# A two-layer graph network: unbounded scatters, a shorter tile plan, rows of layer 1 stored at once, visits counted ahead

## What was changed

Scatters have no bound any more: an edge that isn't its node's last is sent to a row of its own behind the table. The plan of tiles is one step shorter (51 steps for 52), and in its last steps ScalarE squares a tile before it keeps the product of the tile before, and sends the last products itself; the left tiles do likewise. The rows of the last tile are loaded ahead of the left ones. Products are kept one tile further on in `xw_table` (the target index has a tile added), and tile 0 takes those that are not wanted. The first two stored steps of layer 1 are stored right behind their gathers. The visits are counted before the first tile and not behind each of the first seven.

```diff
-STORE_LAG = 1
+AT_ONCE = 2
-PLAN = STEPS + SETTLE
+PLAN = STEPS + SETTLE - 1
-    delta_table = nc.dram_tensor("delta_table", (N_PAD, FEAT), F32, kind="Internal").ap()
+    delta_table = nc.dram_tensor("delta_table", (N_PAD + P * COLS, FEAT), F32, kind="Internal").ap()
...
             first_delta(STEPS - 1, c0_last_out)
+            sp.dma_start(xw_table[tile_rows(0), :].rearrange("(p c) f -> p c f", p=P), c0_tile[:]).then_inc(c0_last_out, 16)
...
-            for i in range(PLAN - STORED, TURNED - 1):
-                xw_store(i)
+            sp.wait_ge(y_ready, 2 * (TURNED - 1))
+            for parts in (slice(0, EVEN_PARTS), slice(EVEN_PARTS, LAST_PARTS)):
+                sp.dma_start(x_in[1][parts], last_rows(x, parts)).then_inc(last_in, 16)
             for g in range(GROUPS - RD, GROUPS):
                 sp.wait_ge(scattered[g % RD], landed(g, RD))
-            sp.wait_ge(y_ready, 2 * (PLAN - FIRST))
-            sp.wait_ge(c0_last_out, 16)
+            sp.wait_ge(c0_last_out, 32)
+            sp.dma_start(d_in[1], delta_table[tile_rows(STEPS - 1), :].rearrange("(p c) f -> p c f", p=P)).then_inc(last_in, 16)
+            sp.wait_ge(y_ready, 2 * TURNED)
...
-            sp.dma_start(d_in[1], delta_table[tile_rows(STEPS - 1), :].rearrange("(p c) f -> p c f", p=P)).then_inc(last_in, 16)
-            for parts in (slice(0, EVEN_PARTS), slice(EVEN_PARTS, LAST_PARTS)):
-                sp.dma_start(x_in[1][parts], last_rows(x, parts)).then_inc(last_in, 16)
...
-            def scatter(source, table, top, at, ready):
+            def scatter(source, table, at, ready):
                 pool.indirect_dma_start(out=table, in_=source, in_offset=None,
-                                        out_offset=bass.IndirectOffsetOnAxis(ap=at, axis=0),
-                                        bounds_check=top, oob_is_err=False).then_inc(ready, 16)
+                                        out_offset=bass.IndirectOffsetOnAxis(ap=at, axis=0)).then_inc(ready, 16)
...
-            for s in range(STEPS + STORE_LAG):
-                if s < STEPS:
-                    l1_gather(s)
-                if s >= STORE_LAG:
-                    l1_keep(s - STORE_LAG)
+            for s in range(STEPS):
+                l1_gather(s)
+                if s < AT_ONCE:
+                    l1_keep(s)
+                elif s > AT_ONCE:
+                    l1_keep(s - 1)
+            l1_keep(STEPS - 1)
...
             act.activation(ids[:, :, :, 0], dst_i ... ACT.Copy,
+                           bias=float(TILE)).then_inc(pair_ids, 1)
...
+            def xw_send(i):
+                act.wait_ge(xw_kept, i + 1)
+                kept = act.value_load(keep[0:1, FIRST + i:FIRST + i + 1], min_val=0, max_val=STEPS - 1)
+                act.dma_start(xw_table[tile_rows(kept), :].rearrange("(p c) f -> p c f", p=P), xw).then_inc(xw_out, 16)
...
             def l0_act(s, tile=None):
...
+                if s >= STEPS:
+                    if tile is not None:
+                        tile_square(i)
+                        tile_deviation(i)
+                    xw_keep(i - 1)
+                    xw_send(i - 1)
+                    if tile is not None:
+                        tile_keep(i, tile)
+                    return
...
-            def left_finish(i):
+            def left_finish(i, tile_before):
                 act.activation(std_warm[:], eps[:], ACT.Sqrt)
...
                 act.activation(ystd[:], yvar[:], ACT.Sqrt, bias=eps[:, 0:1], scale=1.0 / FEAT).then_inc(left_act, 1)
+                xw_keep(i + (TURNED - 1))
+                act.wait_ge(xw_kept, i + TURNED)
+                act.dma_start(xw_table[tile_rows(tile_before), :].rearrange("(p c) f -> p c f", p=P), xw).then_inc(xw_out, 16)
                 act.wait_ge(left_dve, (i + 1) * LD + L_DONE)
...
-            dve.scalar_tensor_tensor(out=row_f[:], in0=ends[:], scalar=SKIP, in1=skip[:],
-                                     op0=ALU.mult, op1=ALU.add).then_inc(tables, 1)
+            dve.copy_predicated(out=skip[:], mask=ends[:], data=dump).then_inc(tables, 1)
...
-            first_rows = slice(PER + 1, PER * STEPS, PER)
+            first_rows = slice(PER + 1, PER * (STEPS - 1), PER)
...
+            for k in range(BCOLS):
+                visits_below(k)
+            then(dve.tensor_scalar(visit_block[:], visit_block[:], BLOCKS - 1.0, None, ALU.min))
+            dve.tensor_copy(visit_block_i[:], visit_block[:]).then_inc(visit_block_ready, 1)
+
             l1_rel(0)
...
-                if t < BCOLS:
-                    visits_below(t)
-                if t == BCOLS:
-                    then(dve.tensor_scalar(visit_block[:], visit_block[:], BLOCKS - 1.0, None, ALU.min))
-                    dve.tensor_copy(visit_block_i[:], visit_block[:]).then_inc(visit_block_ready, 1)
```

More of the change, by code:

```diff
@@ L49 @@
 PAD = 2.0 ** 120
-SKIP = 262144.0
 TILES = COLS // P
@@ L115 @@
 L_SQUARED, L_STD = range(1, 3)
-C_PAIR, C_PART, C_BLOCK, C_VISIT, C_X1, C_LANES = range(1, 7)
+C_PAIR, C_PART, C_BLOCK, C_VISIT, C_DUMP, C_X1, C_LANES = range(1, 8)
 LD, LA = L_DONE, L_STD
@@ L170, in gnn_kernel @@
         same = sb("same", [P, COLS])
-        ends = sb("ends", [P, COLS])
+        ends = sb("ends", [P, COLS], I32)
         floor_f = sb("floor_f", [P, COLS])
@@ L179, in gnn_kernel @@
         skip = sb("skip", [P, COLS])
-        row_f = sb("row_f", [P, COLS])
         one = sb("one", [P, 1])
@@ L283, in gnn_kernel @@
         y, ysq, x1 = (carve((2 * RT + k) * at, TROWS) for k in range(3))
-        assert RT == 2 and SP_WINDOWS % BATCH == 0
+        assert RT == 2 and TURNED % RT == 1 and SP_WINDOWS % BATCH == 0
         xsum = sb("xsum", [P, TROWS])
@@ L305, in gnn_kernel @@
         xw = carve(at_win + at, TROWS)
+        dump_i, dump = spare[:, at_win:at_win + COLS].bitcast(I32), spare[:, at_win + COLS:at_win + 2 * COLS]
         z_out = [c0_tile, z_out1]
@@ L520, in xw_store @@
                 sp.wait_ge(xw_kept, i + 1)
-                tile = sp.value_load(keep[0:1, FIRST + i:FIRST + i + 1], min_val=0, max_val=STEPS)
+                tile = sp.value_load(keep[0:1, FIRST + i:FIRST + i + 1], min_val=0, max_val=STEPS - 1)
                 sp.dma_start(xw_table[tile_rows(tile), :].rearrange("(p c) f -> p c f", p=P), xw).then_inc(xw_out, 16)
@@ L650, in _ @@
             pool.wait_ge(pairs_out, 16)
+            pool.iota(dump_i, pattern=[[1, COLS]], base=N_PAD, channel_multiplier=COLS).then_inc(counters, 1)
             pool.memset(x1, 0.0).then_inc(counters, 1)
@@ L672, in l0_scatter @@
                 for t in range(TILES):
-                    scatter(delta[g % RD][:, t, :], delta_table, N_PAD - 1, row_idx[:, g, t:t + 1], scattered[g % RD])
+                    scatter(delta[g % RD][:, t, :], delta_table, row_idx[:, g, t:t + 1], scattered[g % RD])
             pool.wait_ge(idx_kept, 1)
@@ L681, in _ @@
             need_c0 = pool.value_load(c0_need[:], min_val=1, max_val=C0_PAIRS)
-            pool.wait_ge(c0_last_out, 16)
+            pool.wait_ge(c0_last_out, 32)
             pool.sem_inc(pool_stands, 1)
@@ L739, in _ @@
             ids = pair_tile[0:EDGE_PARTS, :, DST:PAIR_ROW].rearrange("p q (t w) -> p q t w", t=2)
-            act.activation(ids[:, :, :, 0],
-                           dst_i[0:EDGE_PARTS, :].rearrange("p (q t) -> p q t", t=2), ACT.Copy).then_inc(pair_ids, 1)
+            act.activation(ids[:, :, :, 0], dst_i[0:EDGE_PARTS, :].rearrange("p (q t) -> p q t", t=2), ACT.Copy,
+                           bias=float(TILE)).then_inc(pair_ids, 1)
             act.wait_ge(src_coded, 1)
@@ L822, in l0_act @@
                     turns_keep(i - 1)
-                if s < STEPS and tile is not None:
+                if s >= STEPS:
[7 more added lines that the diff above has]
+                    return
+                if tile is not None:
                     tile_centre(i, 0)
@@ L826, in l0_act @@
                     xw_keep(i - 1)
[L827 to L831, removed]
+                l0_inverse(s * PER + 1)
+                if tile is not None:
+                    tile_centre(i, 1)
+                l0_hidden(s, 0, s == 0)
                 if tile is not None:
                     tile_square(i)
[L834 to L837, removed]
+                if s + 1 < STEPS:
+                    l0_inverse(s * PER + 2)
+                l0_hidden(s, 1, s == 0)
                 if tile is not None:
                     tile_deviation(i)
+                if i - 1 >= PLAN - STORED:
+                    xw_send(i - 1)
+                if tile is not None:
                     tile_keep(i, tile)
@@ L860, in _, with left_rows @@
                     act.sem_inc(x1_out, 16)
-            def left_finish(i):
+            def left_rows(tile):
+                return nc.s_assert_within(tile, 0, STEPS - 2, skip_runtime_bounds_check_because="done + left is STEPS - 1")
+            def left_finish(i, tile_before):
                 act.activation(std_warm[:], eps[:], ACT.Sqrt)
@@ L867, in left_finish @@
```

(28 more changed lines are left out.)

## The computation

```python
# layer 0: row = src
seg_sum  = segment_sum(edge_attr, row);  cnt = segment_sum(ones, row)
seg_max  = where(cnt > 0, segment_max(edge_attr, row), 0)
seg_mean = seg_sum / maximum(cnt, 1)
h     = concatenate([seg_sum, seg_max, seg_mean, u[0]], axis=1)
delta = relu(h @ W1 + b1) @ W2 + b2
x = layernorm(x + delta)
# layer 1: row = src, col = dst
aggr = segment_sum(x[col], row)
out  = layernorm(x + relu(aggr @ W.T + b))
```

## Where the time went without the edit

| what | value |
|---|---|
| time, median of 3 | 1874.42 us (1874.35 to 1875.33) |
| the profiled execution's own time | 1875.46 us |
| its span | 1873.5 us |
| VectorE (DVE) busy | 1367.0 us, 73% |
| GpSimd (POOL) busy | 1209.0 us, 65% |
| TensorE (PE) busy | 1067.3 us, 57% |
| ScalarE (ACT) busy | 670.3 us, 36% |

### Profiler output for the unedited kernel

How to read it: one execution, slowest core, us unless ns; L and a number is a source line. 1 busy time by engine, 2 the same in 40 slices (tenths; PEclk the granted TensorE clock), 3 DMA queues, 4 the chain that set the end, 5 groups by cost and what they waited for, 6 DMA issues and landing times.

```text
span 1873.5 us, 21524 instructions
## 1 busy us (share of the span) xinstructions
PE 1067.3 (57%) x4231; PEld 857.8 (46%) x4231; DVE 1367.0 (73%) x2251; ACT 670.3 (36%) x1433; POOL 1209.0 (65%) x1300
## 2 busy tenths in 40 slices
PE   0112567676676657666676666532457666666663
PEld 0001245454455445444554445421456666665663
DVE  9478657676776676677667666451799999889987
ACT  0000135554555455555545555420122222222222
POOL 0002677777777777777777777417777777777730
PEclk9999996566556665666666666555555555555555
DMA  5573455454445445544544454433767777777763
GB/s 111 165 276 138 154 182 166 135 160 148 132 148 156 140 134 155 157 131 140 160 145 134 146 162 126 147 104 73 161 181 189 190 197 197 188 191 196 195 166 94
DMA packets 226122, 293.74 MB, mean 157 GB/s; under 512 B 146681, under 2 KB 152278, under 8 KB 225771
## 3 DMA queue, kind: packets, MB, share of 16 engines
q1 hardware_dynamic: 119135, 175.25, 30.2%
q0 software_dynamic: 42336, 51.61, 14.0%
q10 hardware_dynamic: 64500, 65.36, 10.6%
HBM read 157.73 MB, written 137.01 MB: 157 GB/s over the span
## 4 chain that ended last, share of the span: by engine, by line
DVE 28%; POOL 19%; issue 18%; ACTq 10%; DMA 8%; PE 8%; ACT 5%; another core or an unknown queue 3%; SPq 1%; DVEq 1%; POOLq 0%
POOL ring L655 11%; POOL delta_table L659 8%; DMA ring<-edge_pairs,pair_idx 7%; ACTq L905 6%; PE p_rows L1039 4%; DVE pair_tile L1558 3%; DVE pair_tile L1553 3%; ACTq L434 3%; DVE feats L1324 3%; PE wide L1032 2%; DVE c_tile L1572 2%; DVE z_out L1572 2%; DVE K L1177 1%; DVE xsum L1342 1%
## 5 line engine op out<-in xcount | busy, mean ns | idle before, releaser
L655 POOL DMA_INDIRECT ring<-edge_pairs,pair_idx x392 | 379.1, 967 | 177.0 <-issue 117.4
L655 POOL DMA_INDIRECT ring<-xw_table,dst_idx x392 | 374.7, 956 | 172.9 <-issue 115.8
L659 POOL DMA_INDIRECT delta_table<-ring,row_idx x392 | 392.9, 1002 | 132.5 <-issue 106.7
L1032 PE MATMUL wide<-feats,w 96*128 96x512 f32 x196 | 194.6, 1095 | 273.6 <-DVE feats L1329 273.6
L786 ACT ACTIVATE wide<-pair_tile,xneg 128x64 f32<-128x64 f32 x720 | 178.3, 299 | 219.0 <-DVE xneg L1344 213.2
L1097 PE MATMUL wide<-pair_tile 128*128 128x64 f32 x800 | 177.2, 423 | 126.5 <-DVE pair_tile L1532 126.5
L1097 PEld LDWEIGHTS wide<-pair_tile 128*128 128x128 f32 x800 | 172.5, 332 | 132.2 <-DVE pair_tile L1532 132.2
L1097 PE MATMUL feat_banks<-pair_tile 128*128 128x64 f32 x768 | 170.1, 423 | 105.1 <-DVE pair_tile L1532 98.6
L1039 PEld LDWEIGHTS p_rows<-w,hidden_ring 128*128 128x128 f32 x784 | 193.0, 331 | 50.6 <-issue 50.6
L1097 PEld LDWEIGHTS feat_banks<-pair_tile 128*128 128x128 f32 x768 | 165.6, 332 | 109.6 <-DVE pair_tile L1532 103.0
L1032 PEld LDWEIGHTS wide<-feats,w 96*128 96x128 f32 x196 | 46.3, 294 | 361.0 <-DVE feats L1329 361.0
(11 more groups left out here) (249 smaller groups left out, 1680.5 us busy)
## 6 DMA issues: line engine op xcount, KB each, us to landing
delta_table<-c_tile SPq DMA_DIRECT2D x49, 512.0 KB, 2.7
pair_tile<-delta_table SPq DMA_DIRECT2D x49, 512.0 KB, 6.1
x_table<-pair_tile ACTq DMA_DIRECT2D x49, 512.0 KB, 3.8
pair_tile<-x_table SPq DMA_DIRECT2D x49, 512.0 KB
pair_tile<-in_x SPq DMA_DIRECT2D x48, 512.0 KB, 4.8
xw_table<-pair_tile SPq DMA_DIRECT2D x47, 512.0 KB, 2.8
pair_tile<-edge_rows SPq DMA_DIRECT2D x441, 32.5 KB
edge_rows<-ring POOLq DMA_DIRECT2D x49, 260.0 KB, 3.1
```

The costliest lines, as they stand in the source:

```text
L655: pool.indirect_dma_start(out=target, out_offset=None, in_=table, in_offset=bass.IndirectOffsetOnAxis(ap=at, axis=0)).then_inc(ready, 16)
L659: pool.indirect_dma_start(out=table, in_=source, in_offset=None, out_offset=bass.IndirectOffsetOnAxis(ap=at, axis=0), bounds_check=top, oo ...
L1032: pe.matmul(hid_p, w1[:], feats[n][:], start=True, stop=True).then_inc(hid_psum, 1)
```

## Measured

Run time went down by 1.6%.

The changed kernel takes 1842.49 us, median of four executions (1841.43 to 1855.63), against 1874.38 us: a ratio of 0.9843, with a 95% interval of 0.982 to 0.9867. It is faster by 1.6%, and 1844 us had been forecast. The profiled execution took 1841.47 us, its span is 1839.7 us (1873.5 us before).

The account below looks back on a forecast made before the run. The prediction had GpSimd hardly stopping in layer 0 and VectorE setting layer 1's pace until GpSimd becomes the limit. Gains of 8 + 15 + 7 = 30 us gave 1844 us, between 1829 and 1860.

Parts of the forecast that it names:

- Layer 0, forecast 8 us: GpSimd's 392 scatters without a bound give back 35 ns each, 14 us at most; other waits keep part, so 8 us.
- The rival way to a slower kernel: Layer 0: unskipped rows slow the gathers by half a microsecond in each of 98 groups, 1908 us; chance of slower 0.04.
- Between the layers, forecast 15 us: Between the layers: first left tile's loads some 9 us sooner, squaring first about 4 us and perhaps 2 us; together 15 us.
- squaring a tile before keeping its neighbour's product: ScalarE between the layers: saves about 4 us in the last tile, perhaps 2 us in the two steps before.
- The first left tile was to start 9 us sooner: Between the layers: idle step gone and SyncE queue freed, so its loads can go some 9 us sooner.
- Layer 1, forecast 7 us: Layer 1: 11 us from visit counting, less later rows from GpSimd's waits, with GpSimd becoming the limit; 7 us remain.
- Five or six rounds of visit counting: VectorE in layer 1: of seven rounds moved ahead of the tiles, five or six lay on the path, 11 us.
- GpSimd's early stores: Layer 1: GpSimd waits twice for its own gathers, 2.77 us each, so all later rows come some 5 us later.
- GpSimd then becomes the limit: Layer 1: with later rows some 5 us later, GpSimd and no longer VectorE sets the limit; 7 us remain.

## Review

### Why the prediction was right

The time came out at 1842.5 us for a forecast of 1844 us, well inside its range of 1829 to 1860. The main cause of the gain is the stretch between the layers, 16.7 us shorter in the trace (76.3 to 59.5 us), above all because ScalarE now squares a tile before it keeps and sends the product of the tile before: with that order alone put back, 10.0 of the 16.7 us were lost. Layer 0 gave 7.9 us, and layer 1 gave 9.2 us in the profiled execution, though not in every trace. That the sum lies so near the forecast is in part luck, since errors in the parts cancelled.

*Layer 0, forecast 8 us: right in cause and in size, but by two errors.* The forecast took the bound to be what makes a scatter slower than a gather, by at most 35 ns, and expected other waits to keep part of the 14 us that this makes. Without the bound the scatter fell from 1002 to 981 ns, not to the gather's 967; 21 ns times 392 is 8.2 us, and nearly all of it came through: layer 0 ended 7.9 us sooner. With only the bound put back, at a value that no index reaches, the scatter took 1001 ns again and layer 0 ended 6.4 us later. These ends are known to some 3 us: six traces without a bound have them between 1167.8 and 1173.4 us. The rival way to a slower kernel, that the 2.70 MB of rows written instead of skipped slow the gathers, didn't happen: a gather took 964 ns, and 967 before.

*Between the layers, forecast 15 us: right in sum, wrong in its parts.* Squaring a tile before keeping its neighbour's product was forecast at about 4 us in the last tile and 2 us in the two steps before. It gave 4.8 us in the last tile and 5.9 us in the two steps (12.5 and 12.7 us down to 10.5 and 8.8 us), because there the product's eight matmul pairs and copy lay in the chain of every tile. The first left tile was to start 9 us sooner, by the dropped idle step and the freed SyncE queue, and came only 4.8 us sooner (from scaling to addition, 18.4 to 13.6 us). Those 9 us were there: with ScalarE's old order put back, scaling to addition took 9.4 us. The new order itself takes 4.2 us of them back, which the forecast left out: the load of the first left tile still waits for the store of the tile before, and that store is now issued 2.1 us after the scaling's end and not 0.2, since ScalarE keeps and sends a product first; the load then followed the store by 5.2 us, and by 2.9 us with the old order. The last 1.3 us came behind the last tile's variance, where the matmuls of its product took 1.09 and 3.42 us instead of 1.97 and 3.78.

*Layer 1, forecast 7 us: the size came out, its parts were mis-sized, and it isn't firm.* Five or six rounds of visit counting were priced at 2.0 us each, 11 us. A tile with a round took 12.03 us and one without it 10.8 us, so a round cost 1.2 us: the rest of it had hidden a wait of some 0.7 us for ScalarE's relu. All seven lay on the path: with the rounds put back VectorE was 8.3 us further behind at tile 8, which is nearly the whole gain of the layer. GpSimd's early stores were to make all later rows 5 us late; they waited 0.78 and 1.58 us, 2.4 us together. The statement that GpSimd then becomes the limit isn't borne out. In the profiled execution VectorE stayed 16 us behind GpSimd's stores through nearly all of the layer, at the same pace of 10.93 us a tile; but past the first four tiles it waited for rows once, 0.78 us, and for ScalarE's relu 31.6 us. In five other traces, of the same kernel again and of kernels with at most one round behind a tile, it fell 6 to 10 us further behind on the way, and layer 1 took 612.8 to 620.7 us, against 617.4 us before. Of nine executions of the changed kernel four took 1841 to 1844 us and five 1850 to 1856 us. That the slower ones are those that fell further behind is an inference: the two that were traced took 1841.5 and 1841.9 us, with layer 1 at 608.3 and 612.8 us, and the second was as short because its layer 0 ended 4.1 us sooner. A single extra round of 2 us behind the fourth tile gave 1850.9 to 1854.2 us, hardly to be told from the five times of the unchanged kernel beside it (1841.9 to 1852.8 us). So some 19 to 24 us of the gain were had in every execution, and up to 9 us more depend on how layer 1 runs.

What makes VectorE fall behind is seen in the traces. Between the square and the relu of a tile ScalarE issues loads of rows, each with a register load of its address before it. Such a register load takes 0.28 us, but 77 of the 116 that began 1 to 2 us behind the issue of a store of GpSimd took 0.4 to 1.0 us, and 15 of 2240 others more than 0.4 us. In the profiled execution of the changed kernel none began there; with the bound put back 20 did, and VectorE's waits for the relu came to 41.0 us instead of 31.6 in the same 470 us. The Trainium skill (DMA: Bandwidth & Descriptors, section Issuing engines are not separate DMA queues) says that the sequencer's time for issuing a transfer is usually small beside the transfer. The trace agrees as to size: an issue takes 0.34 us, and the one load of this size whose landing it shows took 1.9 us. But here four issues and the register loads between them take 2.8 us between two steps of VectorE's chain, and VectorE waits for the relu behind them. In the five traces that fell behind, these loads are 44 to 69% of what the tiles took more; the rest is not accounted for. Why the register loads slow down near a store stays open; moving them or the stores wasn't tried.

### What to carry to other kernels

When two engines run at nearly the same pace (here 10.93 us a step and 10.8 us a tile), compare a stage's length in several traces before crediting an edit with it: the same layer 1 took 608 to 621 us by how one engine's steps fell on the other's stores. Price work on an engine by the tile with and without it (here 1.2 us a round), not by its own duration (2.0 us), since it can fill a wait. In an in-order engine put the link that another engine waits for ahead of the copies and stores that nobody waits for yet; that alone was 10 us here. Then look at what the moved work delays in its new place, which was 4 us of another gain. The test on an index cost some 20 ns on each of 392 scatters here, so sending unwanted rows to spare space was worth 6 to 8 us.

### What the runs showed of the hardware

A bound on an indirect scatter of 128 rows costs some 20 ns (1001 against 981 ns) even if no index reaches it. Rows that it skips save no packets: the software queue moved 42336 packets both before and after, with 51.61 MB before and 54.31 MB after.

ScalarE's load of one register from a tile took 0.28 us in the median, and 0.4 to 1.0 us in 77 of the 116 cases that began 1 to 2 us behind the issue of a store of GpSimd (0.87 us at 1603.55 us of the trace with the bound put back, behind a store issued at 1601.63 us).

One layer with the same instructions took between 608.3 and 620.7 us in different kernels and executions. Much of the difference lies in waits of VectorE behind ScalarE's issues (31.6 us for the relu in the trace of 608.3 us, 37 to 41 us in those with a growing lag), and not in GpSimd's gathers of that layer, which took 950 to 956 ns each in all of them.
